# A fused attention and quantised gate kernel: projections placed by first need, first and last loads in another order, weights and integers in 2 KB runs

### Which function is being tuned?

```python
xn = (x - mean(x)) / sqrt(var(x) + 1e-5)          # x: 4 x 2048 x 4096
c_q = xn @ w_q_down                               # 4096 x 1536
q_nope = (c_q @ w_q_up_nope)                      # 32 heads of 128
q_rope = rope(c_q @ w_q_up_rope)                  # 32 heads of 64
c_kv = xn @ w_kv_down                             # 4096 x 512
k_rope = rope(xn @ w_k_rope)                      # 4096 x 64, one for all heads
scores = (q_nope @ w_uk) @ c_kv.T + q_rope @ k_rope.T
probs = softmax(causal(scores / sqrt(192)))
s = concat_heads((probs @ c_kv) @ w_uv.T) @ w_out # 4096 x 4096
w = qweight * scales + scaled_zeros               # int32 0..15, groups of 128
g = silu(xn @ w.T + bias)                         # 4096 x 4096
out = x + s * g
```

### Which lines change?

The latent and rotary key weights become one tensor of 576 columns, projected in two halves of 288; VectorE copies 224 of the latent columns out, and makes the rotary row in the second quarter of its iteration and no longer at the end. Rows have six buffers and no longer five; tile 1 loads after tile 0 has landed, and tile 2 after the second quarter of the weights. The query weights have four buffers, not five. In attention each projection stands nearer to its first use, some of a head's own in that head. The loads of the output stage are issued in slot 2 of the last head, not slot 0. The first two gate blocks are transposed before the row loads 1 to 3. Output weights are stored so that a partition's runs are 2 KB (1 KB before), the integers so that they are 2 KB (4 KB before).

```diff
-    d["wkv_t"] = c(inp["L0_attn_w_kv_down"].reshape(32, 128, KVL).transpose(1, 0, 2))
-    d["wkr_t"] = c(inp["L0_attn_w_k_rope"].reshape(32, 128, DR).transpose(1, 0, 2))
+    wkv = np.concatenate([inp["L0_attn_w_kv_down"], inp["L0_attn_w_k_rope"]], axis=1)
+    d["wkv_t"] = c(wkv.reshape(32, 128, KVL + DR).transpose(1, 0, 2))
...
-    d["wout_t"] = c(inp["L0_attn_w_out"].reshape(4, 8, 128, 16, 256).transpose(3, 0, 2, 1, 4))
-    q = inp["L0_ffn_qweight"].reshape(16, 2, 128, 4, 1024)
-    d["q_t"] = c(q.transpose(0, 3, 2, 1, 4)).astype(np.int32)
+    d["wout_t"] = c(inp["L0_attn_w_out"].reshape(4, 4, 2, 128, 16, 256).transpose(4, 0, 1, 3, 2, 5))
+    q = inp["L0_ffn_qweight"].reshape(16, 2, 128, 4, 2, 512)
+    d["q_t"] = c(q.transpose(0, 3, 1, 4, 2, 5)).astype(np.int32)
...
         def groups_before(h):
-            if h <= 30:
-                return 12 + 11 * h
-            return 12 + 11 * 30 + 10
+            if h == 0:
+                return 6
+            return 20 + 11 * (h - 1) if h <= 30 else 20 + 11 * 29 + 10
+
+        def own_groups_done(h):
+
+            return groups_before(h) + (6 if h == 0 else 3)
+
+        def rotary_group(n):
+
+            return (0, 9)[n] if n < 2 else own_groups_done(n - 2) + 2
...
-            for u in range(4):
-                load_half(u)
+            load_half(0)
+            load_half(1)
+
+            sp.wait_ge(xa_ld[0], 16)
+            sp.wait_ge(xa_ld[1], 16)
+            load_half(2)
+            load_half(3)
...
+            sp.wait_ge(wkv_ld[1], 16)
             load_half(4)
+            load_half(5)
...
-            for u in range(5, 32):
-                sp.wait_ge(a_norm, u - 4)
+            for u in range(6, 32):
+                sp.wait_ge(a_norm, u - 5)
                 load_half(u)
...
             for m in range(12):
-                if m < 5:
-                    gp.wait_ge(a_norm, 28 + m)
+                if m < 4:
+                    gp.wait_ge(a_norm, (27, 28, 31, 32)[m])
                 else:
-                    gp.wait_ge(q_mm, 2 * (m - 4))
+                    gp.wait_ge(q_mm, 2 * (m - 3))
...
             def rotary_row(t):
                 ve.wait_ge(a_kv, t + 1)
+                if t >= 2:
+                    ve.wait_ge(a_tr, t - 1)
+                ve.tensor_copy(ckv_row[t % 2][:, 288:512], ps_kb[t % 2][:, 0:224]).then_inc(a_rowb, 1)
...
                 for q in range(4):
+                    if q == 1 and t >= 2:
+                        rotary_row(t - 2)
                     if t < 16 and q < 3:
...
-                if t >= 2:
-                    rotary_row(t - 2)
...
-                    pe.matmul(ps_kv[t % 2][:], xt[:, K, :], wkv_bf[:, K * 512:K * 512 + 512],
+                    pe.matmul(ps_ka[t % 2][:, 0:288], xt[:, K, :], wkv_bf[:, K * 576:K * 576 + 288],
                               start=(K == 0), stop=(K == 31))
-                    mm = pe.matmul(ps_kr[t % 2][:, 0:64], xt[:, K, :], wkr_bf[:, K * 64:K * 64 + 64],
+                    mm = pe.matmul(ps_kb[t % 2][:, 0:288], xt[:, K, :],
+                                   wkv_bf[:, K * 576 + 288:K * 576 + 576],
                                    start=(K == 0), stop=(K == 31))
...
             project_r(0, 0)
-            project_r(0, 1)
-            for t in range(2):
-                project_q(0, t)
+            project_q(0, 0)
             for t in range(4):
                 project_k(0, t)
-            for t in range(4):
-                project_v(0, t)
             for h in range(H):
-
-                copied_out(7 if h == 0 else groups_before(h - 1) + 5)
-                pe.wait_ge(qr_ld[0], 16 * (h // 2 + 1))
-                pe.wait_ge(qr_ld[1], 16 * (h // 2 + 1))
+                more = h + 1 < H
                 for p in range(8):
                     s = 8 * h + p
+                    if p == 0:
+
+                        copied_out(5 if h == 0 else groups_before(h) - 3)
+                        pe.wait_ge(qr_ld[0], 16 * (h // 2 + 1))
+                    if p == 4:
+
+                        copied_out(own_groups_done(h) - 2)
+                        pe.wait_ge(qr_ld[1], 16 * (h // 2 + 1))
                     scores(h, p)
-                    more = h + 1 < H
-                    if more and p < 4:
-                        project_k(h + 1, p)
+                    if p == 0:
+                        if h == 0:
+                            project_v(0, 0)
+                            project_v(0, 1)
+                        project_v(h, 2)
+                    if more and p == 2:
+                        project_k(h + 1, 0)
+                    if more and p == 5:
+                        project_k(h + 1, 2)
+                    if more and p == 6:
+                        project_k(h + 1, 3)
+                    if more and p == 7:
+                        project_v(h + 1, 0)
                     if s >= LAG:
                         values(s - LAG)
-                    if more and p == 1:
+                    if p == 1:
+                        if h == 0:
+                            project_r(0, 1)
+                        project_q(h, 1)
+                        project_v(h, 3)
+                    if more and p == 2:
+                        project_k(h + 1, 1)
+                    if h < 30 and p == 3:
+                        project_r(h // 2 + 1, h % 2)
+                    if more and p == 4:
                         project_q(h + 1, 0)
-                    if more and p == 3:
-                        project_q(h + 1, 1)
-                    if h < 30 and p == 4:
-                        project_r(h // 2 + 1, h % 2)
-                    if more and p == 5:
-                        project_v(h + 1, 0)
+                    if more and p == 7:
                         project_v(h + 1, 1)
-                    if more and p == 6:
-                        project_v(h + 1, 2)
-                    if more and p == 7:
-                        project_v(h + 1, 3)
...
-                if s == NSLOT - 8:
-                    sp.wait_ge(pj_mm, groups_before(31))
+                if s == NSLOT - 6:
+                    sp.wait_ge(pj_mm, own_groups_done(31))
...
             sp.wait_ge(s_mm, 20 * H)
+            turn_weights(0)
+            turn_outputs(2 * H - 1)
+            turn_weights(1)
             load_rows(1)
             sp.wait_ge(pv_mm, NSLOT)
             load_rows(2)
-            turn_outputs(2 * H - 1)
             sp.wait_ge(o_ld[1], 16 * H)
             load_rows(3)
+            for oc in range(16):
+                if oc >= 1:
+                    turn_weights(4 * oc)
+                    turn_weights(4 * oc + 1)
...
-            gp.wait_ge(pj_mm, groups_before(31))
+            gp.wait_ge(pj_mm, own_groups_done(31))
             for b in range(64):
...
-                gp.dma_start(out=wo_r[b % 4][:].rearrange("p (k n) -> p k n", k=8),
-                             in_=wout_t[b // 4, b % 4]).then_inc(wo_ld[b % 4], 16)
+                gp.dma_start(out=wo_r[b % 4][:].rearrange("p (k n) -> p k n", k=4),
+                             in_=wout_t[b // 4, b % 4].rearrange("k p a n -> p k (a n)")).then_inc(wo_ld[b % 4], 16)
```

More of the change, by code:

```diff
@@ L153, in build_nc @@
     wqr_t = din("wqr_t", (16, 128, 1536), F32)
-    wout_t = din("wout_t", (16, 4, 128, 8, 256), F32)
-    q_t = din("q_t", (16, 4, 128, 2, 1024), I32)
+    wout_t = din("wout_t", (16, 4, 4, 128, 2, 256), F32)
+    q_t = din("q_t", (16, 4, 2, 2, 128, 512), I32)
     scz_t = din("scz_t", (16, 128, 128), F32)
@@ L207, in build_nc @@
         stats = at("stats", [128, 48], F32, R3 + 22 * KB + 1280)
[L208 to L211, removed]
+        wkv_bf = at("wkv_bf", [128, 32 * 576], BF16, R5)
+        xnb = [at(f"xnb{k}", [128, D], BF16, R5 + 36 * KB + 8 * KB * k) for k in range(2)]
+        xa = [at(f"xa{k}", [128, 2048], F32, R5 + 52 * KB + 8 * KB * k) for k in range(4)]
+        xa += [at(f"xa{k + 4}", [128, 2048], F32, R3 + 8 * KB * k) for k in range(2)]
+        wqd_bf = [at(f"wqd_bf{k}", [128, D], BF16, R5 + 52 * KB + 8 * KB * k) for k in range(4)]
         wh = [at(f"wh{k}", [128, 2560], BF16, R5 + 5 * KB * k) for k in range(2)]
@@ L247, in build_nc @@
         ph = ExitStack()
-        ps_kv = [ph.enter_context(nc.psum_tensor(f"ps_kv{k}", [128, 512], F32)) for k in range(2)]
-        ps_kr = [ph.enter_context(nc.psum_tensor(f"ps_kr{k}", [128, 512], F32)) for k in range(2)]
+        ps_ka = [ph.enter_context(nc.psum_tensor(f"ps_ka{k}", [128, 512], F32)) for k in range(2)]
+        ps_kb = [ph.enter_context(nc.psum_tensor(f"ps_kb{k}", [128, 512], F32)) for k in range(2)]
         ps_tr = ph.enter_context(nc.psum_tensor("ps_tr", [128, 1024], BF16))
@@ L270, in build_nc @@
         wkv_ld = [sem(f"wkv_ld{k}") for k in range(4)]
-        wkr_ld = sem("wkr_ld")
-        xa_ld = [sem(f"xa_ld{k}") for k in range(5)]
+        xa_ld = [sem(f"xa_ld{k}") for k in range(6)]
         a_stat = sem("a_stat")
@@ L283, in build_nc @@
         a_row = sem("a_row")
+        a_rowb = sem("a_rowb")
         a_prod = sem("a_prod")
```

(103 more changed lines are left out.)

63 lines of the change are left out of this document (15 added, 48 removed).

### What does the profiler show before the change?

How to read it: one execution, slowest core, us unless ns; L and a number is a source line. 1 busy time by engine, 2 the same in 40 slices (tenths; PEclk the granted TensorE clock), 3 DMA queues, 4 the chain that set the end, 5 groups by cost and what they waited for, 6 DMA issues and landing times.

```text
span 2289.2 us, 48670 instructions; the slowest of 8 cores (2275.9 to 2289.2 us)
## 1 busy us (share of the span) xinstructions
PE 2112.5 (92%) x18897; PEld 1561.4 (68%) x19040; DVE 1082.2 (47%) x2272; ACT 699.1 (31%) x1099; POOL 69.4 (3%) x135
## 2 busy tenths in 40 slices
PE   2889999999999998999899767999999999999998
PEld 1555444666666665666566456888888888888887
DVE  2774000466666665666566525444343443443433
ACT  1554100555555554555555410000000000000000
POOL 0000000000000000000000000000000000000000
PEclk9999999999999999999999888999999999999999
DMA  9658551588888888788877899999999999999892
GB/s 227 224 186 200 147 91 20 92 130 134 131 129 134 130 131 115 128 132 133 117 129 125 169 245 180 186 186 189 174 196 165 213 182 186 190 193 184 196 168 69
DMA packets 564273, 358.06 MB, mean 156 GB/s; under 512 B 497104, under 2 KB 534352, under 8 KB 549072
## 3 DMA queue, kind: packets, MB, share of 16 engines
q1 hardware_dynamic: 510656, 243.25, 56.9%
q0 software_dynamic: 18576, 78.13, 22.8%
q10 hardware_dynamic: 34816, 33.56, 5.2%
HBM read 286.17 MB, written 25.17 MB: 136 GB/s over the span
## 4 chain that ended last, share of the span: by engine, by line
PE 78%; DMA 8%; issue 4%; DVE 4%; SPq 4%; ACT 1%; DVEq 0%; ACTq 0%
PE ps_all L1022 17%; PE ps_all L1001 16%; PE ps_all L579 7%; PE ps_all L633 7%; PE ps_all L709 5%; PE ps_all L696 4%; PE ps_all L642 4%; PE ps_all L665 4%; PE ps_kv L543 4%; PE ps_all L653 4%; PE ps_all L695 4%; DMA PT<-P 3%; SPq L1152 3%; DMA xa<-x_ln 2%; DVE negm L814 2%
## 5 line engine op out<-in xcount | busy, mean ns | idle before, releaser
L1022 PE MATMUL ps_all<-wg_r,xnT 128*128 128x256 bf16 x4096 | 453.2, 274 | 31.1 <-DMA wg_r<-w_nat 23.8
L1085 DVE TENSOR_SCALAR w_nat<-q_st,scz 128x128 bf16<-128x128 int32 x1024 | 266.6, 339 | 409.9 <-DMA wg_r<-w_nat 409.9
L1022 PEld LDWEIGHTS ps_all<-wg_r,xnT 128*128 128x128 bf16 x4096 | 400.7, 98 | 83.6 <-issue 35.6
L1001 PE MATMUL ps_all<-wo_r,oT 128*128 128x256 bf16 x4032 | 445.1, 273 | 12.2 <-PE ps_all L1022 7.3
L1001 PEld LDWEIGHTS ps_all<-wo_r,oT 128*128 128x128 bf16 x4032 | 394.5, 98 | 62.6 <-issue 16.2
L814 DVE TENSOR_REDUCE negm<-ps_all 128x1 f32<-128x2048 f32 (+7 forms) x256 | 347.5, 1357 | 88.5 <-PE ps_all L696 71.5
L882 ACT ACTIVATE P<-ps_all,negm 128x2048 bf16<-128x2048 f32 (+7 forms) x256 | 313.1, 1223 | 239.9 <-DVE negm L814 239.9
L696 PE MATMUL ps_all<-krT,qr 128*128 128x512 bf16 (+1 forms) x640 | 227.0, 363 | 5.1 <-DMA PT<-P 0.2
L695 PE MATMUL ps_all<-kn,qn 128*128 128x512 bf16 (+1 forms) x546 | 196.2, 359 | 17.5 <-ACT P L882 17.2
L709 PEld LDWEIGHTS ps_all<-v,PT 128*128 128x128 bf16 x2304 | 153.2, 99 | 81.6 <-issue 38.7
L709 PE MATMUL ps_all<-v,PT 128*128 128x128 bf16 x2304 | 174.5, 222 | 33.0 <-DMA PT<-P 29.7
(11 more groups left out here) (70 smaller groups left out, 1602.5 us busy)
## 6 DMA issues: line engine op xcount, KB each, us to landing
q_st<-q_t SPq DMA_DIRECT2D x64, 1024.0 KB, 8.3
xa<-x_ln SPq DMA_DIRECT2D x32, 1024.0 KB, 7.2
wo_r<-wout_t POOLq DMA_DIRECT2D x64, 512.0 KB, 13.9
wh<-wh_t POOLq DMA_DIRECT2D x32, 640.0 KB, 8.4
x_t<-x_ln ACTq DMA_DIRECT2D x64, 256.0 KB, 5.1
out_own<-x_t ACTq DMA_DIRECT2D x64, 256.0 KB, 4.7
wqd_bf<-wqd_t POOLq DMA_DIRECT2D x12, 1024.0 KB, 8.5
xnT<-xn_scr SPq DMA_DIRECT2D x4, 2048.0 KB, 9.6
```

Source lines behind the costliest of these rows:

```text
L1001: mm = pe.matmul(bank(rt // 2)[:, (rt % 2) * 256:(rt % 2) * 256 + 256], oT[:, K * NT + rt * 128:K * NT + rt * 128 + 128], wo_r[b % 4][:, k ...
L1022: mm = pe.matmul(bank(4 + rt // 2)[:, (rt % 2) * 256:(rt % 2) * 256 + 256], xnT[:, K * NT + rt * 128:K * NT + rt * 128 + 128], wg_r[b % 4] ...
L1085: op = ve.tensor_scalar(out=w_nat[b % 2][:, w:w + 128], in0=q_st[b % 2][:, w:w + 128], scalar1=scz[oc % 2][:, col:col + 1], scalar2=scz[oc ...
```

### What were the times without the change?

| what | value |
|---|---|
| median of 3 timed runs | 2,489.41 us (2,297.35 to 2,640.49) |
| the profiled execution's own time | 2,290.77 us |
| its span | 2,289.2 us |
| TensorE busy | 2,112.5 us (92%) |
| VectorE busy | 1,082.2 us (47%) |
| ScalarE busy | 699.1 us (31%) |
| moved by DMA | 358.06 MB, mean 156 GB/s |
| granted clock, by core | 0.978 to 0.986 |

### Did it help?

Change in run time: -2.3%.

The changed kernel takes 2,243.15 us in the median of four runs (2,241.31 us the lowest). Against the kernel before on the same chip the ratio is 0.9769, with a 95% interval of 0.9745 to 0.9792: faster by 2.3%. One of the four, at 2,611.21 us, ran with the clock of four cores near 0.82 and is left out of the ratio, as are such runs of the kernel before, two of the three behind its median of 2,489.41 us. The profiled execution took 2,243.96 us (span 2,242.4 us, slowest core 5); that of the kernel before took 2,290.77 us, 46.8 us more.

A forecast was written before the change was run, and what follows sets the result against it. The prediction held TensorE to bound the latent, attention and output stages, with gains only where it stands still or is clocked low: 13 + 2 + 8 + 7 + 18 + 3 = 51 us off 2,290.8 us, giving 2,240 us (2,205 to 2,285 us).

The forecast's parts named there:

- Attention: Attention stage: 8 us off for short waits for exponentials and 7 us off for the last head, 15 us predicted.
- short waits for exponentials: Attention stage: TensorE's short waits for exponentials sum to 17.2 us; 8 us taken off.
- The other 7 us: Last head of attention: query and value groups fall into it and bulk loads start two slots later; 7 us off.
- Hand-over: Before the gate projection: first two weight blocks turned ahead of row loads; 18 us off the 23.8 us wait for gate weights.
- 3 us of clock: Hand-over before the gate projection, where TensorE's clock is 0.68: 3 us off besides the 18 us.
- Rotary row: Latent stage: VectorE makes rotary products early in its iteration, not last; 13 us off TensorE's 14.1 us wait.
- First loads: Start: throttled loads carry the same bytes through the DMA engines; 2 us off the 28.4 us wait for transposed-row copies.
- Output stage: Output stage: TensorE busy 845 of 871 us, other run lengths change nothing it waits for; 0 us.
- strongest counter-case: Output stage: integers' shorter runs cost DMA engines 5% and they set the pace; some 40 us longer, about 2,285 us.

### Why was the prediction right in sum and wrong in its parts?

The prediction took 51 us off the 2,290.8 us of the profiled execution and came to 2,240 us; 46.8 us came off, to 2,243.96 us (median 2,243.15 us, ratio 0.9769). That the sum came out near is luck: attention gave 29.8 us and not 15, the hand-over next to nothing and not 21 us, and these two errors cancelled. The main cause of the measured outcome is the order of the projections in attention: with that order alone the kernel took 2,264.68 us, a ratio of 0.9856, and attention fell from 934.6 to 904.7 us, as in the changed kernel (904.8 us). All times of stages and heads below are means of the eight cores; a head lasts from its first scores to those of the next, and heads are counted from 0.

- **Attention, 15 us predicted, 29.8 us measured: the term was mis-sized, and one large part of it was put at nothing.** The prediction counted 8 us for short waits for exponentials. The usual head fell from 27.6 to 27.0 us, which is 18.9 us in 29 heads: a wait of 0.43 us for an exponential in each, and the short gaps beside it. It counted nothing for waits for transposed probabilities ahead of the last head, with no reason given. These were mostly two long stops on every core, in heads 17 and 24 (7.6 and 5.4 us on core 2), after which TensorE was granted the lower of its two clock levels (1.2 GHz) for 13.7 us in sum; a matmul of 512 columns then took 0.63 us and not 0.38 us. The two heads lasted 15.6 us longer than two usual ones; with smaller stops in other heads, 20.0 us went in sum. Left out as well were new waits in the first head, about 10 us, since attention starts with fewer projections in front of it; a net 6.4 us went back there. The other 7 us were put on the last head, into which one query group and two value groups, about 4.4 us of work, now fall. Its time to the first output matmul grew from 44.3 to 46.6 us, so about 2 us of idle time was filled. With only two projection groups moved, one from the fourth slot to the seventh and one from the seventh to the eighth, and no work moved into the last head, attention took 904.9 us. Taking one value group from the sixth slot to the eighth made the usual head 28.5 us and the kernel slower (ratio 1.0047), though it took most of the long stops away too. Why the transposes are late in heads 17 and 24 of the old order was not shown.
- **Hand-over, 18 us and 3 us of clock predicted, 1.8 us measured with the whole output stage: this step failed.** The prediction moved the first two gate weight blocks ahead of the row loads and said that some of the wait would come back, since the DMA engines are full there; nearly all of it came back, as waiting for rows. Its 23.8 us of waiting for gate weights was also the largest of eight cores, whose mean was 16.6 us. The waits for gate weights, rows and last outputs together were 20.5 us before and 17.7 us changed. With the old order put back in the changed kernel they were 17.1 us and the time was 2,242.63 us, ratio 0.9775: the order is worth nothing. The clock gave nothing back either: 0.82 on core 5 before (1,338 to 1,386 us) and 0.82 changed (1,320 to 1,377 us). The DMA share on that core is 1.07 in this stretch before and 1.09 changed (1,293 to 1,378 us). That the transfers' total sets the end there fits these rows; no run took bytes away, so it is argued, not shown. The Trainium skill ("DMA: Bandwidth & Descriptors", section "Issuing engines are not separate DMA queues") says that transfers started by different engines end up on the same 16 DMA engines and interleave. By that, the trace agrees: transfers issued by SyncE and by GpSimd meet in this stretch, and the share is above 1 with either order (1.05 with the old one put back in the changed kernel).
- **Rotary row, 13 us predicted: right in mechanism, 17.8 us measured.** The prediction took off a wait, once a tile, for rotary products that VectorE made last. Moved alone, that call brought the start of the query projection from 230.7 to 212.9 us (kernel: 2,280.72 us, ratio 0.9925). The prediction went by the named waits; the stops around them went too: TensorE was busy 89 of 100 us before and 99 after.
- **First loads, a gain of 2 us predicted, a cost of 5.6 us measured: this step failed in sign.** The bytes are the same, but tile 2 is now issued only after the second quarter of the weights has landed, and VectorE, in its program order, takes statistics of tile 2 between its copies of tile 0's transposes. The chain of waits of the changed kernel has both transfers in a row (start us, us, what):

```profile
13.38 24.05 DMA wkv_bf<-wkv_t
37.50 16.18 DMA xa<-x_ln
```

  So TensorE's waits for copies at the start grew from 28.4 to 32.2 us, and the first latent matmul moved from about 43 to 58.7 us. With the loads issued at once again it started at 49.4 us and the query projection at 211.9 us instead of 217.5 us. The 6 us left between 43 and 49.4 us were not taken apart. The start as a whole gave 13.2 us: the rotary row's 17.8 us less about 5 us.
- **Output stage, 0 predicted: right within what was measured.** TensorE sets its pace: it was busy 450 of the last 465 us, and 845 of 871 us before. The prediction's strongest counter-case took the integers' runs as 4 KB before; they were 8 KB, and even so the cut to 2 KB did not slow the stage (941.0 us before, 939.2 us changed, 943.6 us with the long runs put back). The Trainium skill ("Perfetto Trace Analysis", section "DMA Optimizations") says that making transfers larger, for instance from 2 KB to 8 KB, can improve throughput much where DMA is the limit. Here the runs made no difference to it: from 1,400 to 2,200 us the DMA share, as mean of the cores, was 1.02 with 8 KB runs in the kernel before and 1.01 with them put back, and 1.02 with 2 KB runs in the changed kernel and 0.99 in it with the old hand-over.

### What carries over to other kernels?

In a softmax pipeline, look slot by slot at what TensorE has to do between a slot's scores and the scores that reuse its banks: one slot short of work costs a wait in every head (0.68 us with one value group moved), a projection bank copied out only behind an exponential costs another (0.80 us there), and two groups moved can be worth as much as a whole new order. Then look at single heads as well as at the usual one: a few long stops, with the lower clock after them, cost as much here as a short stop in each of 29 heads, and a total by releaser hides them. A wait named in a stretch where the DMA engines are full need not be a gain to be had by another order of the same transfers: add up the waits of all who share the engines, as mean of the cores and not of the slowest one, before and after. And before a load is held back to let another through, ask which in-order engine stands behind the one that is held.

### What did the runs show of the hardware?

Cutting 8 KB runs to 2 KB, with 49,000 packets more in the kernel, left the DMA share of the output stage where it was (1.02 and 1.01 with 8 KB, 1.02 and 0.99 with 2 KB). What it changed is GpSimd, which issues half of these loads: from 1,400 to 2,200 us it was busy 27.5 to 30.2 us with 8 KB runs and 38.6 to 39.6 us with 2 KB runs, on all cores of seven kernels. That engine bounds nothing here.

A stop of TensorE of 7.6 us, in a stage where it is otherwise busy 27 of 27.6 us a head, cost 10.9 us: for the rest of the loss it ran at the lower clock level, with 512-column matmuls at 0.63 us and not 0.38 us. Gaps of 0.43 us in every head (kernel before), or of 0.68 and 0.80 us in every head (one value group moved), brought no such drop.

Two kernels that do the same work, and differ in which of 11 projection groups of a head stands in which of 8 slots, were at ratios 0.9867 and 1.0047; their usual heads take 27.1 and 28.5 us.
